# Scan states at a stride of 900 elements, and a new order of work at the chunk border

### Which function is being tuned?

```python
def _mamba(x, W_in, conv_w, conv_b, W_x, W_dt, b_dt, A_log, D_skip, W_out):
    xz = x @ W_in.T
    xi, z = (xz[..., :d_inner], xz[..., d_inner:])
    ...                                   # xc: causal conv of xi, 4 taps
    u = jax.nn.silu((xc + conv_b[:, None]).transpose(0, 2, 1))
    x_dbl = u @ W_x.T
    dt = jax.nn.softplus(x_dbl[..., :dt_rank] @ W_dt.T + b_dt)
    Bs = x_dbl[..., dt_rank:dt_rank + D_STATE]
    Cs = x_dbl[..., dt_rank + D_STATE:]
    A = -jnp.exp(A_log)
    def step(h, inp):
        dt_t, B_t, C_t, u_t = inp
        dA = jnp.exp(dt_t[..., None] * A)
        h = dA * h + (dt_t * u_t)[..., None] * B_t[:, None, :]
        return (h, jnp.einsum('bdn,bn->bd', h, C_t))
    ...
    y = ys.transpose(1, 0, 2) + u * D_skip
    return y * jax.nn.silu(z) @ W_out.T
```

### What was edited?

The states of one unit lie 900 elements apart instead of 898, behind a pad of 2 elements (4 bytes each). At the border of a chunk GpSimd multiplies dt by u at the end of slot 7 rather than in slot 0, and its product with B for unit 1 moves from slot 0 into slot 7 of the chunk before, both ahead of unit 7's product with C. TensorE projects dt ahead of adding the last states of the chunk before, which moves from slot 0 to slot 1. The sigmoid and the product for silu of z come one slot, or one decay, later. The store of dt and dt times u is issued one turn of the loop sooner in the DMA queue's program.

```diff
-POOL_AT = {0: (0, POOL_UNITS[0]), 2: (0, POOL_UNITS[1]), 4: (0, POOL_UNITS[2])}
+POOL_AT = {2: (0, POOL_UNITS[1]), 4: (0, POOL_UNITS[2]), 7: (1, POOL_UNITS[0])}
...
+HS_PAD = 2
...
-    HS = arena.cut(UNITS_M, DG, T1)
+    arena.at = HS_PAD
+    HS = arena.cut(UNITS_M, DG * T1 + HS_PAD)[:, :, 0:DG * T1].rearrange("p u (d t) -> p u d t", d=DG)
+    arena.at += HS_PAD
...
             if j > 0:
-                store_dd(j + 1)
                 spread(j + 1)
             store_c(j + 1)
             spread_c(j + 1, 0)
             spread_c(j + 1, 1)
             load_xs(j + 4)
+            store_dd(j + 2)
...
                 if u == 0:
-                    if j > 0:
-                        add_states(j * NG - 1)
+                    dt_proj(j + 2)
...
                 if u == 1:
-                    dt_proj(j + 2)
                     spread_b(j * UNITS_M + 3)
+                    if j > 0:
+                        add_states(j * NG - 1)
...
                     silu_sigmoid(j + 2, 0)
                     copy_b(gu + 4)
-                    silu_sigmoid(j + 2, 1)
                 put_in(gu + 1)
                 decay(gu + 1)
+                if u == 0:
+                    silu_sigmoid(j + 2, 1)
...
-        def silus(k):
+        def silu(k, n):
...
-            for n, (to, bias) in enumerate(((U[:, k % U_SLOTS, :], conv_bias[:, 0:1]), (SZ[:, k % Z_SLOTS, :], vcol[:, 1:2]))):
-                v.wait_ge(s_sg, 2 * k + n + 1)
-                nc.vector.scalar_tensor_tensor(to, UZ[n][:, 0:T], bias, SE[:, n, :], ALU.add, ALU.mult).then_inc(s_silu, 1)
+            v.wait_ge(s_sg, 2 * k + n + 1)
+            to, bias = ((U[:, k % U_SLOTS, :], conv_bias[:, 0:1]), (SZ[:, k % Z_SLOTS, :], vcol[:, 1:2]))[n]
+            nc.vector.scalar_tensor_tensor(to, UZ[n][:, 0:T], bias, SE[:, n, :], ALU.add, ALU.mult).then_inc(s_silu, 1)
...
-                if u == 0:
-                    silus(j + 2)
+                if u < 2:
+                    silu(j + 2, u)
...
+        times_b(POOL_FIRST)
         for j in range(J):
             for u in range(UNITS_M):
                 times_c(pool, j * UNITS_M + u - 1, s_hc)
                 if u == HALF_UNITS:
                     keep(j, 0)
-                if u == 1:
+                if u == 0:
                     keep(j - 1, 1)
...
                 if u == 7:
                     log_full(j + 2)
                     dt_sum(j + 2)
+                    dtu(j + 2)
                 if u in POOL_AT:
                     ahead, unit = POOL_AT[u]
                     times_b((j + ahead) * UNITS_M + unit)
-                if u == 0 and j > 0:
-                    dtu(j + 1)
```

More of the change, by code:

```diff
@@ L470 @@
 T1 = T + 1
-ARENA = T1 * DG * (UNITS_M + DB_SLOTS) + T * (DG * 4 - 2 + 4 * QUADS + C_SLOTS * HALF_UNITS + 4 + XS_SLOTS + U_SLOTS + Z_SLOTS)
+HS_PAD = 2
+ARENA = HS_PAD * (UNITS_M + 2) + T1 * DG * (UNITS_M + DB_SLOTS) + T * (DG * 4 - 2 + 4 * QUADS + C_SLOTS * HALF_UNITS + 4 + XS_SLOTS + U_SLOTS + Z_SLOTS)
 def scan_programs(nc, I, M, arena, early, bank, pairs, XH, XM, ksel, beta, s_xh, s_silu, s_om, s_ab, s_bc, between):
@@ L1187, in vector @@
         silu_denominators(0)
-        silus(0)
+        silu(0, 0)
+        silu(0, 1)
         silu_denominators(1)
-        silus(1)
+        silu(1, 0)
+        silu(1, 1)
         silu_denominators(2)
```

### What does the profiler show before the change?

One profiled execution on the slowest core, in us unless ns is written; L12 is line 12 of the kernel. 1 busy time (PEld: TensorE's weight loads), 2 busy tenths in 40 slices (PEclk: granted clock), 3 DMA queues, 4 the chain that ended last, 5 costly groups with the idle time before them and its releaser, 6 DMA issues. The chain is left out here.

```text
span 1132.8 us, 19333 instructions; the slowest of 8 cores (1124.9 to 1132.8 us)
## 1 busy us (share of the span) xinstructions
PE 863.1 (76%) x6733; PEld 357.3 (32%) x6733; DVE 802.1 (71%) x914; ACT 772.0 (68%) x1766; POOL 732.4 (65%) x494
## 2 busy tenths in 40 slices
PE   0999757767768777877766877777677879999995
PEld 0444211211122122212211222122122347766773
DVE  4254159899998999899899999999987642222222
ACT  1156668778887887787788778877853278654275
POOL 5100149999999999999999999999997200000001
PEclk9999757767778787888988888796777989999998
DMA  6700178877887777786788777877671100000001
GB/s 151 162 20 1 35 173 179 182 166 173 178 182 168 173 175 172 169 179 157 176 181 180 163 173 173 179 170 171 153 184 27 24 1 2 3 2 2 3 2 58
DMA packets 45364, 136.60 MB, mean 121 GB/s; under 512 B 12792, under 2 KB 18802, under 8 KB 45010
## 3 DMA queue, kind: packets, MB, share of 16 engines
q1 hardware_dynamic: 45266, 135.36, 53.1%
HBM read 107.81 MB, written 16.11 MB: 109 GB/s over the span
## 5 line engine op out<-in xcount | busy, mean ns | idle before, releaser
L1181 DVE TENSOR_TENSOR_SCAN a_arena<-k_pair,a_arena 128x898 f32<-128x898 f32 x224 | 449.0, 2018 | 28.4 <-ACT k_pair L1058 18.0
L713 POOL TENSOR_TENSOR a_arena<-a_arena 128x896 f32<-128x896 f32 x223 | 428.2, 1932 | 15.2 <-PE k_bank L875 10.5
L1058 ACT ACTIVATE k_pair<-a_arena,a_a_neg 128x448 f32<-128x448 f32 x448 | 265.1, 625 | 9.4 <-DVE a_arena L1181 9.1
L861 PE MATMUL k_bank<-a_B,a_sel 96*128 96x448 bf16 x224 | 100.5, 449 | 151.6 <-ACT a_BS L1030 88.4
L1167 DVE TENSOR_TENSOR a_arena<-k_bank,a_arena 128x896 f32<-128x896 f32 x140 | 150.6, 1076 | 16.9 <-PE k_bank L861 14.8
L1250 POOL TENSOR_TENSOR a_arena<-a_BS,a_arena 128x896 f32<-128x896 f32 x84 | 149.1, 1775 | 0.9 <-DMA a_arena<-dd_scratch 0.9
L1806 POOL TENSOR_TENSOR d_OUT<-d_OUT,d_X3BC 128x896 f32<-128x896 f32 x3 | 6.3, 2086 | 220.9 <-ACT d_OUT L1940 220.9
L875 PE MATMUL k_bank<-a_arena,k_ksel 128*32 128x448 f32 x896 | 130.5, 664 | 18.1 <-POOL a_arena L713 15.6
L861 PEld LDWEIGHTS k_bank<-a_B,a_sel 96*128 96x128 bf16 x224 | 23.9, 107 | 288.0 <-ACT a_BS L1030 154.2
L247 PE MATMUL k_bank<-a_arena 96*128 96x448 f32 x168 | 68.9, 566 | 31.5 <-DMA a_arena<-a_arena 30.7
L1813 PE MATMUL k_bank<-d_warm 128*128 128x448 bf16 (+1 forms) x266 | 92.3, 376 | 0.0
(11 more groups left out here) (196 smaller groups left out, 1452.5 us busy)
## 6 DMA issues: line engine op xcount, KB each, us to landing
a_arena<-c_scratch SPq DMA_DIRECT2D x224, 224.0 KB, 5.6
a_arena<-dd_scratch SPq DMA_DIRECT2D x108, 448.0 KB, 7.6
dd_scratch<-a_arena SPq DMA_DIRECT2D x28, 448.0 KB, 2.5
a_arena<-a_XH SPq DMA_DIRECT2D x112, 56.0 KB, 6.5
a_arena<-a_arena SPq DMA_DIRECT2D x12, 232.0 KB, 5.4
a_arena<-a_arena SPq DMA_DIRECT2D x12, 174.0 KB, 4.0
a_arena<-dd_scratch SPq DMA_DIRECT2D x8, 224.0 KB, 7.2
a_arena<-cw_scratch SPq DMA_DIRECT2D x4, 392.0 KB, 8.4
```

The costliest lines, as they stand in the source:

```text
L713: eng.tensor_tensor(HC[:, gu % 4, :, :], CS[:, g % C_SLOTS, gu % HALF_UNITS, :].unsqueeze(1).to_broadcast([P, DG, T]), HS[:, gu % UNITS_M, ...
L861: nc.tensor.matmul(BK[:, 0:T], sel[:, u, :], B3[:, k % 2, :], start=True, stop=True).then_inc(s_bsp, 1)
L1058: ins = nc.scalar.activation(decays(gu, dg), DDB[:, k % 2, br * DG + dg, 0, :], ACT.Exp, scale=a_neg[:, a:a + 1])
L1181: nc.vector.tensor_tensor_scan(h, pairs[gu % 2][:, DA_AT:DA_AT + DG * T1], b, 0.0, ALU.mult, ALU.add).then_inc(s_scan, 1)
```

### How fast was the old version?

| | us |
|---|---|
| median of 3 runs (lowest, highest) | 1134.59 (1134.0, 1149.69) |
| profiled execution, its own time | 1134.63 |
| its span, slowest core | 1132.8 |
| busy: TensorE / VectorE / ScalarE / GpSimd | 863.1 / 802.1 / 772.0 / 732.4 |
| scans on VectorE (L1181), 224 | 449.0 |
| products with C on GpSimd (L713), 223 | 428.2 |
| products with B on VectorE (L1167), 140 | 150.6 |
| products with B on GpSimd (L1250), 84 | 149.1 |

### What did the forecast say?

GpSimd was taken to bound the 28-chunk loop, VectorE next: of 1.24 us saved per chunk (34.7 us), 0.9 to 1.0 would arrive, about 27 us, taking the time from near 1133 to 1108 us, range 1097 to 1125.

### Faster or slower?

Run time went down by 0.98%.

The kernel took 1123.05 us (median of 4 runs, 1119.21 to 1133.29); the ratio to the kernel before is 0.9902, 95% interval 0.9872 to 0.9931. It is about 1% faster, some 11 us, where 1108 us and about 27 us less had been forecast.

A forecast was written before the change was run, and what follows sets the result against it.

The forecast's parts named there:

- Half of GpSimd's products would lose 0.31 us, 34.7 us in all: In the 28-chunk loop, four of eight products of states with C shorten, 1.24 us per chunk, through the stride of 900.
- GpSimd sets the pace of the whole loop: Between 164 and 868 us GpSimd limits all 28 chunks, busy 194.28 us of 200, against VectorE's 187.84.
- VectorE's idle 1.5 us per chunk is the room: VectorE works 24.0 us of a 25.52 us chunk; its idle time limits how much of GpSimd's 1.24 us saving arrives.
- The sum: Of 1.24 us saved per chunk on GpSimd, 0.9 to 1.0 us arrives, about 27 us over the loop.
- waits for TensorE might stay: VectorE's wait for the spread of B on TensorE, 10.4 us in 400, is not touched directly and may stay.
- The new order makes room: At the chunk border, unit 1's scan no longer waits for GpSimd's product with B (3.0 us in 400).
- a wait that the prediction thought would not be touched directly: GpSimd's wait for the states' add, 5.9 us in 400, which may stay.
- The feared loss: Unit 7's product with C ends some 3 us later; VectorE's new wait may cost 1 us a chunk, cancelling the gain.

### Why was the prediction wrong in size and right in direction?

- **Half of GpSimd's products would lose 0.31 us, 34.7 us in all: right.** They lost 35.7 us (428.2 to 392.5), and the reason, the start modulo 16 bytes, is shown: with the same stride of 900 and the states 8 bytes lower, all 223 products took 2.07 to 2.13 us instead of 1.76 to 1.80, and the kernel was 1.7% slower than before. The Trainium skill states in *Advanced Engine Details and Errata*, section "SBUF Cachelines", that SBUF has cachelines of 16 bytes and that taking a different line with each access costs. The two classes of start (1.77 and 2.09 us) fit lines of that length, but how the product's reads fall on the lines, and so whether that is the mechanism, no run here shows.
- **GpSimd sets the pace of the whole loop: this step failed.** It was read from averages, GpSimd busy 97% and VectorE 94% of 200 us, and every chunk was taken to be alike. The loop has four kinds of chunk, in turn, by the work of other blocks that is threaded into them: the norm of later inputs in the first, the projection and statistics of finished rows in the second, the depthwise convolution's matmuls in the third and fourth. The gain per chunk was 0.88, 0.36, 0.63 and 0.05 us, 14.1 us over the loop (712.0 to 697.9), where 0.9 to 1.0 us in each of 28 had been forecast. Only the first kind came close. The third kind's 0.63 comes mostly from two chunks with less work (1.3 and 1.4 us); the nine chunks with full depthwise blocks went from 26.06 to 25.91 us.
- **The main cause of the small gain: most chunks met another limit that stood just behind GpSimd.** In the second kind VectorE has 25.4 us of work of its own and took 25.55. In the two kinds with depthwise matmuls the chunk stays near 26 us while VectorE works 23.6 and GpSimd 22.6 to 23.9; there VectorE waits for steps of TensorE, and of ScalarE behind it, that stand behind the depthwise matmuls in TensorE's order (in one such chunk 1.13 us, behind eight of these matmuls). The proof is in taking each load away from the kernel after. With 13 of 15 depthwise products per block of rows left out the loop went to 683.2 us, 14.7 less, all of it in those two kinds (24.91 to 23.43 and 26.05 to 25.03). With four of GpSimd's steps cut to 16 of 448 columns, about 3.6 us of GpSimd's time per chunk (four steps from 1.13 to 0.22 us), it went only to 688.1, 9.8 less. In the nine chunks with full depthwise blocks, fewer depthwise products brought the mean from 25.91 us to 24.54, the lighter GpSimd to 25.32: GpSimd's steps are a link of the chain there too, but the shorter products with C alone, with the order of work left as before, bought nothing (26.06 before, 26.09). A GpSimd that costs much less thus saves 24 us of the 712, and the stride with the order took 14 of them. Whether the matmuls hold those chunks by their place in TensorE's order or by their amount stays open.
- **VectorE's idle 1.5 us per chunk is the room: the error in numbers.** The sum counted on 0.9 to 1.0 us of that idle time in every chunk. The prediction itself granted that waits for TensorE might stay, but it left out the wait for the decays (ScalarE's exp ahead of each scan), 13.6 us between 185 and 840 us, VectorE's largest there. VectorE's listed idle in that stretch went from 37.5 to 28.6 us only. The chunk whose 25.52 us the sum was built on holds depthwise matmuls, and is of the kind that moved least.
- **The new order makes room: half right.** Alone it shortened the loop by about 4 us, the stride alone by 8.0, both together by 14.1. But not for the reason given. The scan of unit 1 did not stop waiting for GpSimd's product with B: VectorE spent 6.5 us on that after, with up to 10.1 before ("issue"), and 16.0 with the new order alone. The product now stands behind the whole softplus chain on GpSimd, which itself waits for ScalarE (11.9 us, 4.9 before). What the order took away is a wait that the prediction thought would not be touched directly, GpSimd's for TensorE's add of the states: from 7.7 to 2.2 us with the order alone, and from 17.5 with the stride alone to 12.1 with both (185 to 840 us, mean of eight cores).
- **The feared loss, the gate (VectorE's product of the summed states with silu of z) as a new wait, did not come:** VectorE waited 0.5 us for it in 655.

So the shortest account: 35.7 us of GpSimd's work went away and the loop shortened by 14.1, about 4 of which the new order gives by itself. Most of the rest bought nothing, because the chunks with full depthwise blocks were held by a chain through TensorE and ScalarE, and those of the second kind by VectorE's own work.

### What carries over to other kernels?

Where a loop carries other work in some of its turns, read busy shares and waits by the kind of turn, from one fixed instruction to its next occurrence, and give each kind its own bound; a mean of 97% can hide turns in which that engine already waits. The worth of a faster engine is lopsided near balance: with the order of work of before, products with C 36.0 us longer in all (464.2 against 428.2, the states at the slow start) cost 21.8 us of the loop, and products 34.6 us shorter gave 8.0. And a wait that ends on one instruction may come from what stands ahead of that instruction in its engine's order. When TensorE's spread of B (the matmul that VectorE's product with B waits for) was moved ahead of the depthwise matmuls in its slot, VectorE's wait for it fell from 14.2 to 1.7 us, its wait for the decays rose from 7.1 to 19.8, and the loop stayed (699.2 against 697.9).

### What did the hardware show that was not expected?

GpSimd's product of two f32 tensors, 128x896, took 1.77 us or 2.09 us according to where the states start modulo 16 bytes, a difference of 18% at one and the same shape and stride. Two starts, 8 bytes apart, were run. VectorE's scan, which writes the same buffer, did not care: 2.018 us before and 2.016 after.
